# Transposing the expert slots on VectorE from 32-feature pieces, with the order of projections and first expert tiles changed

## The edit

Slot rows are no longer transposed by TensorE. They are loaded from HBM in pieces of 32 features, 128 B each: partitions 32j to 32j + 31 get features 32j to 32j + 31 of every row, pieces 2 and 3 issued by SyncE and 0 and 1 by ScalarE. VectorE's transpose, which works in squares of 32 by 32, then gives the transposed tile in SBUF, so the matmul transposes, the PSUM bank and ScalarE's copy go. The nine single blocks move from the first nine groups of four units to the last nine. The first slot rows are requested ahead of the outputs of attention chunk 6. The projections of chunk 1 stand between the gate logits of chunks 2 to 4. ScalarE spreads 5 of 8 key copies and VectorE 3 (4 and 4 before), and all 8 of chunk 0 are VectorE's. VectorE's slot weights come behind the second unit's hidden half.

```diff
--- before.py
+++ after.py
@@ -33,6 +33,7 @@
+ON_ACT = 5
...
@@ -148,7 +149,7 @@
         p_s = ps[:, 0:4, 0:2 * NJ * H]
         p_o = ps[:, 4:6, 0:NS * REGIONS * VW]
         p_d = bank[6]
-        p_x, p_y = bank[0], [bank[1], bank[7]]
+        p_y = [bank[1], bank[7]]
...
...
@@ -241,9 +241,10 @@
 
         def blocks(u):
 
-            if u % RING == RING - 1 and u // RING < SINGLE_TILES:
-                return PAIR_BLOCKS + u // RING, 1
-            return SH * (u - min(u // RING, SINGLE_TILES)), SH
+            n = u // RING - (NU // RING - SINGLE_TILES)
+            if u % RING == RING - 1 and n >= 0:
+                return PAIR_BLOCKS + n, 1
+            return SH * (u - max(n, 0)), SH
 
         def blocks_out(u):
 
@@ -253,6 +254,7 @@
         out_v = out.rearrange("(p t) c -> p t c", p=P)
         ybuf_v = ybuf[0:NY].rearrange("(p t k) c -> p t k c", p=P, k=TOP)
         slots_v = slots.rearrange("(n p) c -> p n c", p=P)
+        slots_b = slots.rearrange("(n p) c -> p n c", p=32)
         slots_f = slots.rearrange("(p n) c -> p (n c)", p=P)
 
         w1_at, b1_at, w2_at, b2_at = 0, HID, HID + HB, HID + HB + HID
@@ -287,7 +289,7 @@
             def load_queries_and_keys(m):
                 b = m % 2
                 at_least(sp, scores, 2 * (m - 1))
-                at_least(sp, spread_a, m - 1)
+                at_least(sp, spread_a, m - 2)
                 at_least(sp, spread_v, m - 1)
                 sp.wait_ge(written[m % STAGES], 32 * (m // STAGES + 1))
                 for k, to in ((0, qk[:, b, 1]), (1, keys[:, b])):
@@ -339,8 +341,10 @@
                     gather_outputs(m - 1)
             def load_slots(u):
                 r, (at, n) = u % RING, blocks(u)
-                at_least(sp, xg_tr, u - RING + 1)
-                sp.dma_start(xg[:, r, 0:n], slots_v[:, at:at + n, 0:DM]).then_inc(xg_in[r], 16)
+                at_least(sp, xgT_ready, u - RING + 1)
+                for j in range(2, 4):
+                    sp.dma_start(xg[32 * j:32 * j + 32, r, 0:n].rearrange("p n (i c) -> p (n i) c", c=32),
+                                 slots_b[:, 4 * at:4 * (at + n), 32 * j:32 * j + 32]).then_inc(xg_in[r], 16)
 
             def load_weights(u):
                 r, (at, n) = u % RING, blocks(u)
@@ -352,14 +356,14 @@
             sp.wait_ge(slot_ready, 1)
             for u in range(RING):
                 load_weights(u)
-            write_outputs(NC - 2)
-            gather_outputs(NC - 2)
-            sp.wait_ge(spread_a, NC)
+            sp.wait_ge(spread_a, NC - 1)
             sp.wait_ge(spread_v, NC)
             sp.wait_ge(routed, 16 * TOP * NT)
             load_slots(0)
+            sp.dma_start(metas, slots_v[:, :, DM:ROW]).then_inc(metas_in, 16)
             load_slots(1)
-            sp.dma_start(metas, slots_v[:, :, DM:ROW]).then_inc(metas_in, 16)
+            write_outputs(NC - 2)
+            gather_outputs(NC - 2)
             load_slots(2)
             load_slots(3)
             write_outputs(NC - 1)
@@ -531,28 +535,26 @@
             stage_heads(0)
             for c in range(2, NC):
                 transposed_tokens(c)
-            stage_head(1, 0)
+                if 3 < c < 7:
+                    stage_head(1, c - 4)
+            write_values(1)
+            stage_head(2, 0)
             act.wait_ge(gexp_in, 1)
             nc.scalar.activation(c2, g1, ACT.Exp).then_inc(gexp, 1)
-            stage_head(1, 1)
-            stage_head(1, 2)
+            stage_head(2, 1)
+            stage_head(2, 2)
             act.wait_ge(gexp_in, 2)
             nc.scalar.activation(gm[:, 5, :], gm[:, 2, :], ACT.Exp).then_inc(gexp, 1)
-            write_values(1)
-            stage_head(2, 0)
-            stage_head(2, 1)
+            write_values(2)
+            stage_head(3, 0)
+            stage_head(3, 1)
             act.wait_ge(sum_mm, 1)
             nc.scalar.copy(spread, p_sums.unsqueeze(2).to_broadcast([P, 2, P])).then_inc(sums_spread, 1)
             act.wait_ge(gexp_in, 3)
             nc.scalar.activation(gm[:, 4, :], gm[:, 3, :], ACT.Exp).then_inc(gexp, 1)
-            stage_head(2, 2)
-            write_values(2)
-            stage_head(3, 0)
-            spread_keys(0, range(0, NJ // 2))
-            stage_head(3, 1)
             stage_head(3, 2)
             write_values(3)
-            spread_keys(1, range(0, NJ // 2))
+            spread_keys(1, range(0, ON_ACT))
             exps(0, 0)
             stage_heads(AHEAD)
             exps(0, 1)
@@ -564,7 +566,7 @@
                     stage_head(later, 0)
                 exps(k, 0)
                 if k + 1 < NC:
-                    spread_keys(k + 1, range(0, NJ // 2))
+                    spread_keys(k + 1, range(0, ON_ACT))
                 if later < NC:
                     stage_head(later, 1)
                 load_values(k, range(0, 4))
@@ -573,12 +575,6 @@
                     stage_head(later, 2)
                     write_values(later)
 
-            def copy_slots(u):
-                act.wait_ge(xg_tr, u + 1)
-                at_least(act, h_mm, HB * (u - RING + 1))
-                n = blocks(u)[1] * P
-                nc.scalar.copy(xgT[:, u % RING, 0:n], p_x[:, 0:n]).then_inc(xgT_ready, 1)
-
             def hidden(u):
                 r, n = u % RING, blocks(u)[1] * P
                 act.wait_ge(h_mm, HB * u + len(even))
@@ -587,11 +583,22 @@
                     nc.scalar.activation(hT[:, r, j, 0:n], p_h[j][:, 0:n], ACT.Relu,
                                          bias=wb[:, r, b1_at + j:b1_at + j + 1]).then_inc(h_act, 1)
 
-            copy_slots(0)
+            def load_slots(u):
+                r, (at, n) = u % RING, blocks(u)
+                at_least(act, xgT_ready, u - RING + 1)
+                for j in range(2):
+                    act.dma_start(xg[32 * j:32 * j + 32, r, 0:n].rearrange("p n (i c) -> p (n i) c", c=32),
+                                  slots_b[:, 4 * at:4 * (at + n), 32 * j:32 * j + 32]).then_inc(xg_in[r], 16)
+
+            act.wait_ge(spread_a, NC - 1)
+            act.wait_ge(spread_v, NC)
+            act.wait_ge(routed, 16 * TOP * NT)
+            for u in range(RING):
+                load_slots(u)
             for u in range(NU):
                 hidden(u)
-                if u + 1 < NU:
-                    copy_slots(u + 1)
+                if u > 0 and u + RING - 1 < NU:
+                    load_slots(u + RING - 1)
 
         @block.vector
         def _(dve):
@@ -668,7 +675,7 @@
                 last.then_inc(spread_v, 1)
 
             dve.wait_ge(mask_ready, 2)
-            spread_keys(0, range(NJ // 2, NJ))
+            spread_keys(0, range(NJ))
             a, rs, second = (gm[:, k, :] for k in range(3))
             dve.wait_ge(gate_in, 32)
             dve.wait_ge(gate_mm, NC)
@@ -810,7 +817,7 @@
                 differences(k, 0)
                 transposed(k, 0)
                 if k + 1 < NC:
-                    spread_keys(k + 1, range(NJ // 2, NJ))
+                    spread_keys(k + 1, range(ON_ACT, NJ))
                 if k > 0:
                     normalise(k - 1)
                 maxima(k, 1)
@@ -822,6 +829,14 @@
                     tiles_before(0, pair_of, eid)
                     tiles_before(1, single_of, eid_single)
                     tile_experts()
+            def transpose_slots(u):
+                r, n = u % RING, blocks(u)[1] * P
+                dve.wait_ge(xg_in[r], 64 * (u // RING + 1))
+                at_least(dve, h_mm, HB * (u - RING + 1))
+                v.transpose(xgT[:, r, 0:n], xg[:, r, 0:blocks(u)[1]].rearrange("p n c -> p (n c)")).then_inc(xgT_ready, 1)
+
+            dve.wait_ge(ex_ready, 2 * NC)
+            transpose_slots(0)
             add_attention(NC - 3)
             normalise(NC - 1)
 
@@ -862,12 +877,17 @@
                 last.then_inc(ys_ready, 1)
 
             hidden(0)
-            slot_weights()
-            dve.wait_ge(dst_ready, 1)
-            add_attention(NC - 2)
+            transpose_slots(1)
             for u in range(1, NU):
                 hidden(u)
+                if u + 1 < NU:
+                    transpose_slots(u + 1)
+                if u == 1:
+                    slot_weights()
+                    dve.wait_ge(dst_ready, 1)
                 outputs(u - 1)
+                if u == 1:
+                    add_attention(NC - 2)
                 if u == 3:
                     add_attention(NC - 1)
             outputs(NU - 1)
@@ -978,18 +998,19 @@
             for c in range(3, NC):
                 transpose_tokens(c)
                 gate_logits(c - 1)
+                if c < 6:
+                    project(1, c - 3)
             gate_logits(NC - 1)
-            project_all(1)
-            project(2, 0)
-            project(2, 1)
+            project_all(2)
+            project(3, 0)
+            project(3, 1)
             sum_choices()
-            project(2, 2)
+            project(3, 2)
             count_choices()
-            project_all(3)
 
             def wait_for_heads(k):
```

(19 more changed lines are left out.)

## What the kernel has to compute

```python
xn = _layernorm(x)                                   # over the 128 features
Q, K, V = ((xn @ W.T).reshape(b, s, 16, 8) for W in (Wq, Wk, Wv))
scores = einsum('bshd,bstd->bsht', Q, K) / sqrt(8)   # heads against heads, per token
attn_out = einsum('bsht,bstd->bshd', softmax(scores), V).reshape(b, s, 128) @ Wfc.T
gate_scores = softmax(einsum('btc,ce->bte', xn, Wg) + bg)
h = relu(einsum('btc,ech->bteh', xn, W1) + b1)       # hidden width 512
expert_out = einsum('bteh,ehc->btec', h, W2) + b2
topk_scores, topk_idx = top_k(gate_scores, 2)
ffn_out = sum(take(expert_out, topk_idx) * softmax(topk_scores))
return x + attn_out + ffn_out
```

## The kernel as it stood

| what | value |
|---|---|
| time, median of 3 | 313.04 us (312.75 to 314.27) |
| profiled execution: its own time / its span | 313.37 us / 311.6 us |
| busy PE / DVE / ACT / POOL | 83% / 59% / 32% / 48% of the span |
| PE busy from 170 to 260 us | 90.0 of 90 us |
| mean granted TensorE clock, 24 to 30, 30 to 36, 36 to 42 us | 0.70, 0.50, 0.66 |
| mean granted TensorE clock, 146 to 152 us | 0.50 |
| last scatter of routed rows begins (POOL L438) | 133.24 us |
| last matmul ends / last expert scatter issue begins | 285.6 us / 288.08 us |

### One profiled run, no edit

The page is one execution under the profiler, slowest core; times in us unless marked ns, Lnnn a source line. Parts: engine busy times, 40 slices in busy tenths (PEclk is TensorE's granted clock), DMA queues, the critical chain, the costliest instruction groups (busy, mean ns, idle before and its releaser), DMA issues.

```text
span 311.6 us, 8235 instructions
## 1 busy us (share of the span) xinstructions
PE 257.4 (83%) x3225; PEld 217.0 (70%) x3225; DVE 185.0 (59%) x468; ACT 99.9 (32%) x210; POOL 148.6 (48%) x169
## 2 busy tenths in 40 slices
PE   0299996899989977975999999999999999998000
PEld 0259754467558866864889989999999999998000
DVE  7995576767647988852464445454544454545084
ACT  4333157446344134100323243242333333241000
POOL 4734022777777777710035446463454635445300
PEclk9996597999999999998699999999999999999755
DMA  6997099999899976597968787887987989761398
GB/s 179 412 368 154 2 159 200 192 180 250 229 197 262 217 204 181 150 322 141 93 170 244 237 250 252 247 253 222 283 236 231 264 242 282 222 221 37 109 404 328
DMA packets 89430, 68.76 MB, mean 221 GB/s; under 512 B 64448, under 2 KB 74176, under 8 KB 89392
## 3 DMA queue, kind: packets, MB, share of 16 engines
q1 hardware_dynamic: 76032, 56.06, 66.3%
q0 software_dynamic: 4320, 9.15, 8.5%
q10 hardware_dynamic: 9040, 3.03, 4.6%
HBM read 43.61 MB, written 24.61 MB: 219 GB/s over the span
## 4 chain that ended last, share of the span: by engine, by line
PE 67%; DVE 13%; DMA 7%; issue 4%; SPq 3%; ACT 3%; POOL 1%; POOLq 0%; ACTq 0%; DVEq 0%
PE ps L1037 19%; PE ps L1046 19%; PE ps L906 8%; PE ps L939 7%; PE ps L921 5%; PE ps L895 3%; DMA stage<-slots 3%; PE ps L1027 2%; DMA o_heads<-on 2%; PE ps L889 2%; DVE xt L879 2%; ACT qk L504 2%; DVE xt L877 2%; DVE vb L635 1%; DMA vb<-ybuf 1%
## 5 line engine op out<-in xcount | busy, mean ns | idle before, releaser
L462 POOL DMA_INDIRECT ybuf<-ex,dst_of x71 | 68.0, 957 | 89.4 <-DVE ex L861 75.4
L438 POOL DMA_INDIRECT slots<-xrow,slot x64 | 63.2, 988 | 24.7 <-issue 19.2
L1037 PE MATMUL ps<-dif,wb 128*128 128x256 f32 (+1 forms) x320 | 70.8, 365 | 0.9 <-ACT dif L580 0.6
L1046 PE MATMUL ps<-wb,xrow 128*128 128x128 f32 x568 | 69.8, 275 | 0.0
L1046 PEld LDWEIGHTS ps<-wb,xrow 128*128 128x128 f32 x568 | 66.6, 192 | 0.7
L1037 PEld LDWEIGHTS ps<-dif,wb 128*128 128x128 f32 x320 | 54.5, 194 | 7.6 <-issue 1.5
L587 ACT ACTIVATE xrow<-ps,wb 128x256 f32<-128x256 f32 (+1 forms) x80 | 31.7, 447 | 82.8 <-PE ps L1037 82.8
L833 DVE TENSOR_SCALAR xrow<-ps,wb 128x256 f32<-128x256 f32 (+1 forms) x80 | 32.7, 450 | 34.3 <-PE ps L1037 34.3
L939 PE MATMUL ps<-vb,etz 128*32 128x72 f32 x1024 | 34.3, 302 | 6.8 <-DVE etz L783 4.0
L939 PEld LDWEIGHTS ps<-vb,etz 128*32 128x32 f32 x1024 | 31.4, 126 | 11.7 <-issue 6.1
L857 DVE TENSOR_TENSOR ex<-ps,wb 128x256 f32<-128x256 f32 (+1 forms) x40 | 15.8, 395 | 36.8 <-PE ps L1046 36.8
(11 more groups left out here) (125 smaller groups left out, 217.6 us busy)
## 6 DMA issues: line engine op xcount, KB each, us to landing
wb<-in_wpack SPq DMA_DIRECT2D x40, 578.0 KB, 4.8
slots<-xg SPq DMA_DIRECT2D x1, 4795.0 KB, 21.4
qkv<-stage SPq DMA_DIRECT2D x17, 256.0 KB, 6.0
vb<-ybuf SPq DMA_DIRECT2D x8, 512.0 KB, 6.7
xg<-slots SPq DMA_DIRECT2D x31, 128.0 KB, 5.0
xt<-in_x SPq DMA_DIRECT2D x4, 512.0 KB, 7.0
qk<-qkv SPq DMA_DIRECT2D x8, 256.0 KB
xg<-qkv SPq DMA_DIRECT2D x8, 256.0 KB
```

The lines of the kernel that those rows point to most:

```text
L438: pool.indirect_dma_start(out=slots, out_offset=bass.IndirectOffsetOnAxis(ap=slot[:, k, t:t + 1], axis=0), in_=xrow[:, t, :], in_offset=No ...
L462: pool.indirect_dma_start(out=ybuf, out_offset=bass.IndirectOffsetOnAxis(ap=dst_of[:, at + n:at + n + 1], axis=0), in_=ys[:, u % RING, n, ...
L1037: mm(p_h[j][:, 0:n], wb[:, r, w1_at + j * P:w1_at + (j + 1) * P], xgT[:, r, 0:n], start=True, stop=True).then_inc(h_mm, 1)
L1046: last = mm(p_y[u % 2][:, n * DM:(n + 1) * DM], hT[:, r, j, n * P:(n + 1) * P], wb[:, r, w2_at + j * DM:w2_at + (j + 1) * DM], start=(j == ...
```

## On the chip

Run time went up by 0.92%.

The changed kernel takes 316.14 us (median of 15 runs) where the kernel before takes 313.85 us in the same comparison: 1.0092 times as long, 95% interval 1.0065 to 1.0119. It is slower by 0.9%. Ratios are worked out from the fast runs of both kernels in one comparison and so differ a little from the quotient of two medians (here 1.0073). A second comparison later gave 1.0155 (1.0087 to 1.0224). The profiled execution took 318.72 us with a span of 317.0 us, 5.4 us more than the span of 311.6 us before; it is at the slow end of its kernel's runs, and a second profile of the changed kernel, shown with the experiments, has a span of 312.4 us.

A forecast was written before the change was run, and what follows sets the result against it. The prediction took the expert stage to be bound by TensorE, busy without a gap. Its terms, -4.5 - 1.3 - 1 + 1.5, sum to about -5.3 us, giving 307.7 us, range 301 to 317.

The forecast's parts named there:

- Step 1: Expert stage: the matmul transposes leave TensorE, gaining at most 7.2 us; VectorE's roughly 14 us more fit in.
- Step 2: Expert stage: 128 B slot packets add 2.1 us of DMA per cycle, losing 2 to 3 of the 7.2 us.
- the rival by which the time would be 318 us: Expert stage: at 23 ns per 128 B read, cycles become DMA-bound at 13.9 us, 6 us more; no separate chance given.
- Step 3: Start of expert stage: first slot rows leave before chunk 6's heads, whose projection then waits; 1 us gain counted.
- Step 4: Gate logits: three projections between them delay slot numbers and routing by about 4 us; 1.5 us lost.
- Step 5: End of kernel: the single block there saves one of two last scatters, 1.3 us.

## Looking back

### Why the prediction was wrong

The prediction was 307.7 us, 1.7% faster, in a range of 301 to 317 us; the kernel became 0.9% slower, 316.14 against 313.85 us.

**Main cause.** The change took work from TensorE, but it put waits in the place of that work. First, SyncE, which issues most loads in one order, now asks for the slots' weights ("metas", in pieces of 36 B) ahead of the attention outputs of chunk 6, for which TensorE waits in its own order: it idled 8.4 us (7.8 us in a second profile), and the fourth unit began 29.3 us (26.5 us) after the last weighing of values instead of 23.0 us. Secondly, four units of the expert stage take 13.33 us (13.21 us) instead of 13.28 us, though the matmul transposes are gone: once in each such cycle, behind the outputs of the single block, TensorE waits, in four cycles of eight for VectorE's transpose, which stands behind the relu (0.47 us each), and in the other four for the unit's expert weights (0.92 to 1.25 us each); in the second profile it was six and two. With the metas load moved behind those outputs alone the kernel took 309.87 us, 0.5% less than the kernel before; with the transpose put ahead of the relu alone 312.68 us, 0.3% more than before (interval -0.2% to +0.8%); with both 308.43 us, 0.8% less, while the change as made took 315.45 us beside it, 1.6% more than before. So the two orders decide between slower and faster.

**Step 1, the transposes leave TensorE, at most 7.2 us gained.** The work did leave: TensorE's busy time fell by 9.2 us. The gain did not arrive. The prediction compared VectorE's busy time, 15.0 of 30 us, with the 14 us to be added in the whole stage (16.2 were measured) and found room. That is the step that failed: an engine with idle time can still hold the path by its order. After a single block's outputs TensorE has 0.89 us of work between the hidden matmuls, VectorE has 0.88 us of relu and then 0.43 us of transpose; the wait was 0.47 us, and a cycle without any wait for weights took 13.04 us where the prediction had 12.5 us for the matmuls alone. In the kernel with the transpose first the cycle took 12.89 us on average. The Trainium skill, "VectorE: DVE Perf Modes", section "The three transpose paths", says that VectorE transposes only in 32 by 32 blocks; the pieces of 32 features exist for that, and the trace shows VectorE's 128x256 tile at 0.43 us.

The other part of this step was not in the prediction at all: the lead of the weight loads. A unit's weights are asked for once the outputs of the unit four places earlier are summed. Before, from that issue to the hidden matmuls behind the single's outputs, TensorE had 5.06 us of work, and it never waited:

```profile
202.87 0.35 SPq L349 DMA_DIRECT2D wb<-in_wpack  x1
...
207.93 1.97 PE L1037 MATMUL ps<-dif,wb 128*128 128x256 f32 x8
```

In the changed kernel the same stretch is 5.91 us with a wait of 1.25 us in it (196.71 to 202.62 us), so 4.66 us of work, and from 170 to 285 us a load lands in a median of 5.1 us (4.8 us before). With the transposes gone TensorE simply comes sooner than the weights. This is read from the traces; no run issued the weights earlier to test it.

**Step 2, 2.1 us of DMA time more per cycle.** The direction was right and the size near: a 128 B packet took 13.6 ns (19 estimated, under a bound of 23 ns from the attention stage), a whole row of 512 B 25.7 ns (38 assumed, for which the prediction names no row), so a cycle has (3584 x 13.6 - 896 x 25.7) ns / 16 = 1.6 us more, and the DMA share rose from 0.82 to 0.92. But the stage did not become DMA-bound, as the rival by which the time would be 318 us had it, at 13.9 us a cycle (its own figures, 23 and 38 ns, give 14.1). With whole rows loaded by the same number of transfers the kernel still took 0.45% more than the one before. So the measured 316.14 us is near that rival's time, but it came another way. The Trainium skill, "DMA: Bandwidth & Descriptors", section "Why small descriptors are slow (HBM only)", puts about 3 cycles of overhead on each packet beside 32 B beats; counted so, four of 128 B take 28 cycles against 19 for one of 512 B, an estimate of 1.5 times. The runs show 54.4 against 25.7 ns, 2.1 times, and the measurement decides.

**Step 3, asking for the slot rows earlier gains 1 us net.** This had the wrong sign, and it is the term most in error: +6.3 us in one profile of the changed kernel, +3.5 us in the other. The prediction saw that the projection of chunk 6 would wait for its outputs and counted 1 us, but had no price for metas standing between. That price could be read in the trace before: the slot loads issued behind metas took 6.39 us to issue there too (at 145.28 us), only that the outputs had already gone at 135.96 us. From 139 to 150 us in the changed kernel, SyncE's queue q1 (packets, MB, share of 16 engines) was:

```profile
q1 hardware_dynamic: 10229, 0.75, 98.0%
```

These are 10229 packets for 0.75 MB, and nearly full engines; 9088 of the packets (71 x 128) are those of metas, by the size of the load. The Trainium skill, "DMA: Bandwidth & Descriptors", section "Queues, rings and completion order", says that each DMA engine takes a row's descriptors in ring order; the trace agrees, as metas, issued at 139.85 us, landed after 10.3 us, and the second unit's rows, next in that queue, could be transposed only at 150.88 us, while ScalarE's slot loads on the other queue landed in a median of 5.4 us.

**Step 4, projections between the gate logits delay routing by 4 us, of which 1.5 us are lost.** This term was wrong as well: the numbers of the slots were ready at 50.0 us instead of 50.8 us, the last scatter began at 132.83 instead of 133.24 us, and the last weighing of values 0.4 us earlier. The prediction took the low clock of the stretch as given, and the clock there was high in the changed kernel (see below).

**Step 5, 1.3 us saved at the end by one scatter fewer.** Right in kind and nearly in size: one scatter instead of two behind the last matmul, and 25.0 instead of 26.0 us from there to the end.

**What stays open.** Waits for weights come in some cycles only (4.2 us in one profile of the changed kernel, 2.1 us in the other), and what decides in which was not settled. Even with both orders put right the kernel gained 0.8% and not 1.7%; 1.8 us of waits for weights and 3.1 us ahead of the third unit, whose rows then stood behind metas, were left in its trace. Nor was it tried what the slots' weights on VectorE, behind the second unit's hidden half and ahead of the third unit's relu, cost; the third unit to the fourth took 5.0 us with them there and 3.7 us before, with TensorE waiting 1.3 us. How the time ahead of the expert stage came to differ by up to 3 us between profiles of kernels that are alike there is open too, and some of the gains above may lie in it. What the 128 B pieces cost in time lies between 0.5% and 1.1% by the ratios of separate comparisons, which is not much more than their intervals.

### What to carry to other kernels

Work moved off the bound engine is gained only if the engine that takes it over delivers in time in every step of the pattern, so check the shortest step of a cycle and the order on the new engine, not its busy share; and ask whether the loads that step needs still arrive in time once the work ahead of it is gone. When a load is moved ahead of another in one queue, price all that now stands between, above all transfers of tiny pieces: in this kernel a load in 36 B pieces held the next one for 8.6 us, and moving it brought 1.4 to 2.0% against the change as made. Here a transfer that TensorE waited for in its own order belonged ahead of one that was needed later.

### What the runs showed of the hardware

The granted clock moved with the order of the work. Before it was 0.70, 0.50 and 0.66 from 24 to 42 us. Windows of the changed kernel from 24 to 60 us (PE, PEld, DVE, ACT, POOL busy; then granted clock, DMA share, GB/s):

```profile
24.00:30.00 6.00, 6.00 (x39) 4.42 (x39) 3.27 (x8) 2.30 (x5) 2.67 (x7) 1.00 0.68 141
...
36.00:42.00 6.00, 3.22 (x10) 1.34 (x9) 5.19 (x15) 2.69 (x7) 0.00 (x0) 0.91 0.92 188
...
48.00:54.00 6.00, 2.79 (x17) 0.80 (x4) 5.17 (x11) 1.10 (x2) 2.44 (x3) 0.76 0.54 151
54.00:60.00 6.00, 5.33 (x68) 2.46 (x68) 2.70 (x5) 1.70 (x3) 4.72 (x5) 0.50 0.79 158
```

With projections between the gate logits the clock was full (2.4 GHz) from 24 to 36 us and 0.91 from 36 to 42 us, and low later: from 54 to 60 us it was 0.50, the lower level of 1.2 GHz, after a stretch in which TensorE was busy for 3.22 of 6 us and, from 48 to 54 us, for 2.79 of 6. Two projection matmuls took 1.10 us at 26 us and 2.07 us at 55 us. The start of the expert stage shows the same: behind the 8.4 us of idle TensorE the granted clock was 0.50 from 154 to 158 us, and the second unit's eight hidden matmuls took 3.58 us, where the third unit's took 1.89 us at full clock. In the first stage the order won 0.8 us for the routing; the first maxima of the scores began 2.2 us earlier (49.91 against 52.13 us), but the first weighing of values only 0.2 us earlier (61.19 against 61.39 us), with projections at the low clock in between.
